# A decoder block and a second attention on 8 cores: scores computed once and transposed as probabilities on TensorE, two heads' values in one 32-column group, q instead of z in the last attention

### Which function is being tuned?

```python
# block, per batch element; tgt is [112, 256], src is [375, 256]
scale = C ** (-0.5)
x = layernorm(tgt, ln1_g, ln1_b)
q, k, v = heads(split(x @ sa_wqkv))
wei = q @ k.T * scale                              # [16, 112, 112]
wei = softmax(where(causal & ~padding, wei, -inf))
result = tgt + merge(wei @ v) @ sa_wproj + sa_bproj
xq, xs = layernorm(result, ln2_g, ln2_b), layernorm(src, ln2_g, ln2_b)
k2, v2 = heads(split(xs @ ed_wkv)); q2 = heads(xq @ ed_wq)
wei2 = softmax(q2 @ k2.T * scale)                  # [16, 112, 375]
result = result + merge(wei2 @ v2) @ ed_wproj + ed_bproj
h = relu(layernorm(tgt, ln3_g, ln3_b) @ ff_w1 + ff_b1)
result = result + (h @ ff_w2 + ff_b2)
# second attention ("L1"), one head of 256 channels, mask [112, 375]
q, k, v = result @ Wq.T + bq, src @ Wk.T + bk, src @ Wv.T + bv
scores = where(mask == 0, -1e9, q @ k.T)
out = softmax(scores) @ v + result
```

### Which lines change?

The change rewrites both attentions of the block and the last attention.

- Scores are computed once, as queries x keys, negated by the sign in the query mask `parity`; VectorE takes the row minimum. In the cross-attention ScalarE takes the exponential straight from PSUM and accumulates its row sums. In the self-attention VectorE subtracts the scores from the minimum into SBUF, ScalarE takes the exponential, VectorE sums.
- The probabilities are transposed on TensorE (`sa_PT`, `x_PT`: 16 transposes, and 48 in the cross-attention) and copied out by ScalarE or VectorE.
- The values of two heads lie in one 32-column group, each padded with zeros to 32 columns, and accumulate in one bank; the output is directly the transposed attention, and it is multiplied with the transposed reciprocals of the sums (`sa_R`, `x_R`). `pvT`, `nT` and `aT` fall away.
- The PSUM banks: three for scores (`ringS`), two for ScalarE's other tiles, two for VectorE's, one for the values.
- `ffn_dn` and the cross-attention's projection accumulate in one score bank, emptied once.
- The last attention projects the block's result with Wq (`q1`, after `x_r2`) instead of `z` ahead of time; its mask is added by a bfloat16 product (`l1_fill`); the exponential, its transposes and the output are cut in three and two parts.
- The order of steps, the order of loads and the split of the copies between ScalarE and VectorE are new; GpSimd keeps only the constants and the layer norm's power.

The diff, cut to its core:

```diff
 
 G1, B1, G3, B3, G2, B2, BQ, BK, BED, BF2 = range(10)
@@ -45,29 +44,37 @@
 
 
 
-
-
 STEPS = [s.strip() for s in """
...
-    x_aT 0, x_nT 3, ffn_dn 0, x_aT 1, z 1 0, x_half, x_proj, l1_b, l1_exp, l1_s, l1_r2, v1 0, v1 2, v1 1, l1_pT, l1_out""".split(",")]
-
-
...
-
-
-EITHER = ("k1", "z", "v1", "v2", "ffn_up", "ffn_dn", "k2", "xs_T", "sa_aT", "x_aT", "x_mxT", "l1_pT")
-TO_ACT = {n: 1 for n in ("x_T", "qka", "sa_mxT", "sa_aug", "ln2_T", "q2a", "x_st")}
-TO_DVE = {n: 1 for n in ("x_T", "ln2_T", "qkv", "v", "sa_pre", "sa_nT", "sa_proj", "q2v", "x_max", "x_nT", "x_half", "l1_b",
-                         "l1_r2", "l1_out")}
+    consts, warm 10, x_stats, warm 4, sa_pre 0, sa_pre 1, hide, sa_pre 2, x_hat, x_T, qkv, qka, y_stats, sa_exp 0,
+    v, sa_s 0 1 2, k1 0, sa_min 0, sa_pre 3, sa_exp 1, sa_s 3, sa_sub 0, sa_min 1, sa_min 2, sa_PT 0, sa_sub 1,
+    sa_sub 2, sa_exp 2, sa_min 3, k1 1, y_bias, sa_sub 3, sa_sum 0, sa_PT 1, sa_exp 3, sa_sum 1, sa_sum 2, sa_PT 2,
+    sa_sum 3, ffn_up 4, sa_rs, sa_PT 3, y_hat, ffn_up 6, ffn_up 7, sa_pv 0, sa_pv 1, sa_mul, sa_R, xs_T 1, xb,
+    ffn_up 0, xs_T 0, sa_proj, ln2_stats, k2 0, ln2_hat, k2 1, ln2_T, v2 2, q2a, x_exp 0 0, q2v, v2 0, x_s 0 0,
+    x_exp 0 1, x_exp 0 2, x_min 0 0, x_min 0 1, x_s 0 1, x_s 0 2, ffn_up 1, v2 1, x_min 0 2, ffn_up 5, ffn_up 2,
+    x_min 0 3, x_min 1 0, x_exp 0 3, x_s 0 3, x_s 1 0, x_min 1 1, x_s 1 1, x_exp 1 0, x_exp 1 1, x_exp 1 2,
+    x_PT 0 0, ffn_up 3, x_PT 0 2, x_min 1 2, x_s 1 2, x_min 1 3, x_s 1 3, x_PT 0 1, x_exp 1 3, x_PT 1 0, x_PT 0 3,
+    x_s 2 0, x_min 2 0, x_min 2 1, x_s 2 1, x_PT 1 2, x_exp 2 0, v1 2, x_rs 0, x_exp 2 1, x_PT 1 1, x_PT 1 3,
+    x_exp 2 2, x_s 2 2, x_min 2 2, x_min 2 3, x_min 3 0, masks, x_exp 2 3, x_exp 3 0, x_s 2 3, x_s 3 0, x_pv 0,
+    x_PT 2 0, x_PT 2 2, x_PT 2 1, x_min 3 1, x_PT 2 3, x_s 3 1, x_exp 3 1, x_min 3 2, x_exp 3 2, x_s 3 2, x_s 3 3,
+    x_exp 3 3, x_R 0, x_PT 3 0, x_pv 1, x_min 3 3, x_pv 2, x_rs 1, x_PT 3 2, x_PT 3 1, x_PT 3 3, ffn_dn 0, x_mul 0,
+    x_mul 1, x_pv 3, x_half, x_R 1, ffn_dn 1, x_r2, x_proj, v1 0, q1 0, q1 1, l1_fill, l1_exp 0, l1_exp 1, l1_min,
+    l1_s, l1_r2, v1 1, l1_exp 2, l1_pT 0, l1_rs, l1_pT 1, l1_pT 2, l1_out""".split(",")]
+
+
+BY_DVE = {"ffn_up 2", "ffn_up 4", "ffn_up 5", "ffn_up 6", "k2 0", "l1_pT 0", "q1 0", "q1 1", "sa_PT 1", "v1 1", "v1 2",
+          "v2 0", "v2 2", "x_PT 0 0", "x_PT 0 1", "x_PT 0 2", "x_PT 1 0", "x_PT 1 2", "x_PT 2 0", "x_PT 2 2",
+          "x_PT 3 2", "x_R 0", "xs_T 1"}
+
...
+PV_TILE = X_TILE + H
+R2_TILE = PV_TILE + 1
+L1_TILE = R2_TILE + 1
 
 
 def numbered(tiles, dve):
@@ -118,7 +125,7 @@
         x_in = sb("x_in", [T, C])
         y_in = sb("y_in", [P, NJ, C])
         yT = sb("yT_sb", [P, CC, J])
-        padu = sb("padu", [P, T], U8)
+        padu = sb("padu", [P, PADW], U8)
...
         half = sb("half", [P, 1])
-        ones = sb("ones", [P, T])
+        nbq = sb("nbq", [P, CC])
 
 
         stats = sb("stats", [P, 5, 6])
@@ -164,59 +171,53 @@
...
+                if kind == "sa_exp":
+                    act.wait_ge(s_emptied, g + 1)
+                    act.activation(sp_[:, g, :], sd[:, g, :, :].rearrange("t i s -> t (i s)"), ACT.Exp).then_inc(sexp_set, 1)
+                if kind == "sa_PT":
+                    act.copy(spT[:, g, :], tile(s)[0:T, 0:G * T]).then_inc(a_emptied, 1)
+                if kind == "sa_R":
+                    act.copy(R["sa"][:, :, :].rearrange("p c t -> p (c t)"), tile(s)[:, 0:CC * T]).then_inc(a_emptied, 1)
+                if kind == "x_exp":
+                    n = G * g + int(args[1])
+                    c, l = quad(g)
+                    act.wait_ge(xmin_set, n + 1)
+                    act.activation(xp[:, n, :], scores(X_TILE + n)[0:T, 0:J], ACT.Exp, bias=xmin[:, n:n + 1], scale=-1.0,
+                                   accum_out=per_head(total["x"])[:, c, int(args[1]), l:l + 1]).then_inc(s_emptied, 1)
+                if kind == "x_PT":
+                    act.copy(xpT[:, G * g + int(args[1]), :], tile(s)[0:JC, 0:NJ * T]).then_inc(a_emptied, 1)
...
-                if kind == "z":
-                    lo, hi = HALVES[int(args[1])]
-                    act.copy(zT[:, g, lo:hi], tile(s)[:, 0:hi - lo]).then_inc(a_emptied, 1)
                 if kind == "v1":
                     act.copy(v1[:, g, :], tile(s)[0:JC, 0:C]).then_inc(a_emptied, 1)
                 if kind == "ffn_up":
                     act.activation(hT[:, g, :], tile(s)[:, 0:T], ACT.Relu, bias=ffb1[:, g:g + 1]).then_inc(a_emptied, 1)
-                if kind == "ffn_dn":
+                if kind == "q1":
                     t = tile(s)
-                    act.wait_ge(bsum_set, 1)
...
+                       .then_inc(a_emptied, 1)
                 if kind == "l1_exp":
-                    act.wait_ge(l1neg_set, 1)
-                    act.activation(l1p[:, :], s2[:, :], ACT.Exp, bias=l1neg[:, :], accum_out=l1sum[:, :])\
-                       .then_inc(l1p_set, 1)
+                    act.wait_ge(l1min_set, 1)
+                    act.activation(l1p[:, JC * g:JC * g + JC], scores(L1_TILE)[0:T, JC * g:JC * g + JC], ACT.Exp,
...
+            def recip_of_sums(a, n, lo, hi):
+                dve.reciprocal(rs[a][:, lo:hi], total[a][:, lo:hi]).then_inc(rs_set[a], 1)
+                dve.wait_ge(rs_set[a], n)
+                dve.tensor_copy(rs_wide[a][:, lo:hi, :], rs[a][:, lo:hi].unsqueeze(2).to_broadcast([T, hi - lo, D]))\
+                   .then_inc(rs_wide_set[a], 1)
...
+                if kind == "sa_min":
+                    dve.wait_ge(s_filled, g + 1)
+                    dve.tensor_reduce(smin[:, g, :], scores(g)[0:T, 0:G * TW].rearrange("t (i s) -> t i s", i=G),
+                                      AX.X, ALU.min).then_inc(smin_set, 1)
+                if kind == "sa_sub":
+                    dve.wait_ge(smin_set, g + 1)
+                    dve.tensor_tensor(sd[:, g, :, :], smin[:, g, :].unsqueeze(2).to_broadcast([T, G, T]),
+                                      scores(g)[0:T, 0:G * TW].rearrange("t (i s) -> t i s", i=G)[:, :, 0:T],
+                                      ALU.subtract).then_inc(s_emptied, 1)
+                if kind == "sa_sum":
+                    dve.wait_ge(sexp_set, g + 1)
+                    dve.tensor_reduce(per_head(total["sa"])[:, :, g, :],
+                                      sp_[:, g, :].rearrange("t (c l s) -> t c l s", c=CC, l=2), AX.X, ALU.add)\
+                       .then_inc(stotal_set, 1)
...
+                if kind == "sa_mul":
+                    dve.wait_ge(pv_filled, 1)
+                    dve.wait_ge(*emptied("sa_R"))
+                    dve.tensor_tensor(aT["sa"][:, :, :].rearrange("p c t -> p (c t)"), pvb[:, 0:CC * T],
+                                      R["sa"][:, :, :].rearrange("p c t -> p (c t)"), ALU.mult).then_inc(aT_set["sa"], 1)
...
+                if kind == "x_min":
+                    n = G * g + int(args[1])
+                    dve.wait_ge(s_filled, X_TILE + n + 1)
+                    dve.tensor_reduce(xmin[:, n:n + 1], scores(X_TILE + n)[0:T, 0:J], AX.X, ALU.min).then_inc(xmin_set, 1)
+                if kind == "x_rs":
+                    dve.wait_ge(s_emptied, X_TILE + HL * (g + 1))
+                    recip_of_sums("x", g + 1, HL * g, HL * g + HL)
+                if kind == "x_mul":
+                    dve.wait_ge(*emptied(f"x_R {g}"))
+                    if g == 0:
+                        dve.wait_ge(pv_filled, 2)
+                        dve.tensor_tensor(aT["x"][:, 0, :], pvb[:, 0:T], R["x"][:, 0, :], ALU.mult).then_inc(aT_set["x"], 1)
+                    else:
+                        dve.wait_ge(s_filled, PV_TILE + 1)
+                        dve.tensor_tensor(aT["x"][:, 1, :], scores(PV_TILE)[:, 0:T], R["x"][:, 1, :], ALU.mult)\
+                           .then_inc(s_emptied, 1)
+                if kind == "x_r2":
+                    dve.wait_ge(s_filled, R2_TILE + 1)
+                    dve.wait_ge(bsum_set, 1)
+                    dve.tensor_tensor(r2T[:, :, :], scores(R2_TILE)[:, 0:CC * T].rearrange("p (c t) -> p c t", c=CC),
+                                      bsum[:, :].unsqueeze(2).to_broadcast([P, CC, T]), ALU.add).then_inc(s_emptied, 1)
...
+                if kind == "l1_min":
+                    dve.wait_ge(s_filled, L1_TILE + 1)
+                    dve.tensor_reduce(l1min[:, :], scores(L1_TILE)[0:T, 0:J], AX.X, ALU.min).then_inc(l1min_set, 1)
...
+                if kind == "l1_out":
+                    dve.wait_ge(l1rs_set, 1)
+                    dve.wait_ge(v_emptied, v_first["l1_r2"] + 1)
+                    for n in range(CC):
+                        dve.wait_ge(v_filled, v_first[s] + n + 1)
+                        lo, hi = P * n, P * n + P
+                        dve.scalar_tensor_tensor(out=result[:, lo:hi], in0=ringV[0:T, (v_first[s] + n) % VR, 0:P],
+                                                 scalar=l1rs[:, :], in1=r2b[:, lo:hi], op0=ALU.mult, op1=ALU.add)\
```

(173 more changed lines are left out.)

443 lines of the change are left out of this document (135 added, 308 removed).

### What did one profiled run look like?

The page is one execution under the profiler, slowest core; times in us unless marked ns, Lnnn a source line. Parts: engine busy times, 40 slices in busy tenths (PEclk is TensorE's granted clock), DMA queues, the critical chain, the costliest instruction groups (busy, mean ns, idle before and its releaser), DMA issues.

```text
span 70.2 us, 1572 instructions; the slowest of 8 cores (68.7 to 70.2 us)
## 1 busy us (share of the span) xinstructions
PE 63.8 (91%) x589; PEld 49.0 (70%) x589; DVE 34.0 (48%) x108; ACT 26.8 (38%) x69; POOL 12.7 (18%) x30
## 2 busy tenths in 40 slices
PE   3996979899999999999998999999999999999640
PEld 1332957487876868895956899788889599578510
DVE  1964493838922316662819745649204222258020
ACT  0803143936656350245444434647383301003400
POOL 5427405005000000300039993000000000000000
PEclk9999999999999999999999999999995599999999
DMA  0799999999998200000000000000000000000002
GB/s 2 151 158 286 302 310 327 286 344 357 359 294 312 102 5 9 0 0 5 0 0 0 0 9 0 0 0 9 0 0 0 0 0 0 0 9 0 0 0 65
DMA packets 2537, 6.50 MB, mean 93 GB/s; under 512 B 418, under 2 KB 754, under 8 KB 2274
## 3 DMA queue, kind: packets, MB, share of 16 engines
q1 hardware_dynamic: 2384, 6.39, 30.0%
q10 hardware_dynamic: 146, 0.01, 0.2%
HBM read 6.28 MB, written 0.11 MB: 91 GB/s over the span
## 4 chain that ended last, share of the span: by engine, by line
PE 82%; DVE 9%; issue 2%; POOL 1%; ACT 1%; DVEq 0%
PE ringA L656 10%; PE ringA L759 9%; PE pvb L680 7%; PE pvb L791 7%; PE ringV L656 7%; PE ringV L829 6%; PE ringV L884 6%; PE ringA L867 5%; PE ringV L867 2%; PE ringA L732 2%; PE ringV L932 2%; PE ringV L797 2%; PE ringV L913 2%; PE ringA L768 2%; DVE mx_sa L560 2%
## 5 line engine op out<-in xcount | busy, mean ns | idle before, releaser
L570 DVE TENSOR_REDUCE mx_x<-ringV 112x1 f32<-112x375 f32 x16 | 8.0, 541 | 5.1 <-PE ringV L829 5.1
L759 PE MATMUL ringA<-q2m,k2T 32*125 32x112 f32 x96 | 9.7, 280 | 0.0
L759 PEld LDWEIGHTS ringA<-q2m,k2T 32*125 32x125 f32 x96 | 8.8, 183 | 0.1
L400 ACT ACTIVATE pT_x<-ringA 125x336 f32<-125x336 f32 x16 | 7.0, 451 | 4.4 <-PE ringA L768 4.4
L829 PE MATMUL ringV<-k2T,q2m 32*112 32x375 f32 x32 | 7.4, 515 | 0.0
L680 PE MATMUL pvb<-warm 128*128 128x512 bf16 x14 | 5.1, 542 | 1.2 <-DVE warm L464 1.2
L300 POOL TENSOR_TENSOR rstd<-veps,half 112x1 f32<-112x1 f32 (+1 forms) x3 | 2.0, 669 | 16.6 <-DVE veps L451 16.6
L768 PE MATMUL ringA<-nmx,minus 32*125 32x336 bf16 x16 | 4.8, 301 | 0.0
L680 PEld LDWEIGHTS pvb<-warm 128*128 128x128 bf16 x14 | 1.8, 132 | 4.0 <-issue 2.5
L884 PE MATMUL ringV<-hT,w_sb 128*128 128x112 f32 x32 | 4.0, 280 | 0.1
L884 PEld LDWEIGHTS ringV<-hT,w_sb 128*128 128x128 f32 x32 | 3.7, 191 | 0.6 <-DVE attn_x L586 0.4
(11 more groups left out here) (177 smaller groups left out, 122.4 us busy)
## 6 DMA issues: line engine op xcount, KB each, us to landing
w_sb<-w SPq DMA_DIRECT2D x2, 1024.0 KB, 14.1
wqk_sb<-wqk SPq DMA_DIRECT2D x1, 512.0 KB, 5.6
wkv_sb<-wkv SPq DMA_DIRECT2D x1, 512.0 KB, 10.0
wproj_sb<-wproj SPq DMA_DIRECT2D x2, 256.0 KB, 13.1
wq_sb<-wq SPq DMA_DIRECT2D x2, 256.0 KB, 10.4
y_in<-y SPq DMA_DIRECT2D x1, 384.0 KB, 6.7
yT_sb<-yT SPq DMA_DIRECT2D x1, 375.0 KB, 8.6
wv_sb<-wv SPq DMA_DIRECT2D x1, 256.0 KB, 7.1
```

Of the source, the lines that this page charges most:

```text
L400: act.activation(pT["x"][:, G * g + int(args[1]), :], tile(s)[0:JC, 0:NJ * T], ACT.Exp, scale=SCALE)\
L570: dve.tensor_reduce(mx["x"][:, g, i:i + 1], tile(s)[0:T, 0:J], AX.X, ALU.max).then_inc(v_emptied, 1)
L759: mm(t[0:JC, T * j:T * j + T], k2T[rows, c, JC * j:JC * j + JC], q2m[rows, c, l, :], start=(j == 0), stop=False)
```

### How long did it take before?

| | before |
|---|---|
| median of 3 runs (lowest to highest) | 72.17 us (71.67 to 72.23) |
| the profiled execution's own time | 71.98 us |
| span of its slowest core (core 6) | 70.2 us |
| spans of the 8 cores | 68.7 to 70.2 us |
| PE busy | 63.8 us, 91% of the span, 589 instructions |
| PE weight loads busy | 49.0 us, 70% |
| VectorE (DVE) busy | 34.0 us, 48%, 108 instructions |
| ScalarE (ACT) busy | 26.8 us, 38%, 69 instructions |
| GpSimd (POOL) busy | 12.7 us, 18% |
| chain that ended last, by engine | PE 82%, DVE 9%, issue 2% |

### Faster or slower?

The edit saved 9.4% of the run time.

The kernel after takes 65.31 us (median of 4 runs, 65.23 to 65.49), beside 72.19 us of the kernel before on the same chip. The ratio is 0.9065, with a 95% interval of 0.9019 to 0.9112: 9.4% faster.

What follows compares the result with a forecast made beforehand. The prediction took TensorE to bound the kernel before, with the cross-attention becoming balanced after. From 72.2 us it took 6 us for the cross-attention and 2 us for the self-attention, added 1.5 us for latencies: 66.0 us, range 62.8 to 69.4.

Steps and rivals of the forecast that it cites:

- The term for the cross-attention: Cross-attention: the stage becomes balanced between TensorE and ScalarE and takes about 20 us instead of 26.
- the second set's share of the chain: Second scores on TensorE: removing them and their added maxima was priced by their chain lines, 9 us in all.
- The balance itself: Cross-attention: ScalarE has some 17 us of work, TensorE about as much, VectorE 12 us.
- nine to seven: Cross-attention copies: ScalarE takes nine of sixteen transposed tiles at about 0.45 us each, VectorE seven.
- The term for the self-attention: Self-attention: a longer VectorE chain (subtract, sum) eats part of TensorE's saving, and 2 us of it remain.
- The allowance of 1.5 us for latencies: Whole kernel: 1.5 us added for latencies between engines that TensorE no longer covers.
- The end: Last attention: loses about 0.5 us net to q1, which waits for the block's result, and gains about 0.5 us by finer parts.
- The rival, a clock at half in the cross-attention: Cross-attention: waits drop TensorE's clock to 1.2 GHz, its 16 us take 8 us longer, 74 us total; slower given 0.07.

### Why the prediction came out, and where its terms were wrong

The prediction was 66.0 us, and 65.31 us was measured. The mechanism was right; the closeness of the number is in part luck, since a term 4 us too large and several too small cancelled.

**What bounds the kernel.** The prediction took both kernels to go by TensorE's work, and the change as less of it. That held. Before, PE was busy for 63.8 of 70.2 us; after, for 58.5 of 63.6 us. The main cause of the 6.9 us is work taken off TensorE, shown by putting pieces of it back into the new kernel: the second self-attention scores cost it 3.6 us (68.94 us), the 16 instructions of z (the last attention's keys projected with Wq) 2.3 us (67.60 us). Each is close to the price of those instructions in a row, 3.5 and 2.5 us. The first price is not what the old kernel paid: there the second self-attention scores took 1.6 us of the chain, and leaving them out of the old kernel alone gave only 0.8 us (0.1 to 1.4). They were interleaved over different groups of 32 rows, and the put-back ones were not. The new kernel's own self-attention scores show what that does: 24 instructions over three groups took 1.01 us, eight in one group 0.96 us. So the pieces can't be added up to the whole.

**Where the time went.** On a core at full clock in both runs, the first product of the self-attention's projections came 1.3 us later than before; the way from it to the cross-attention's first score took 20.6 us instead of 25.4 us, 4.8 us less; the cross-attention took 1.8 us less and the stretch to the result 0.3 us less; the store took 0.3 us more. Not all of the 4.8 us belongs to the self-attention: the order of steps now puts half a tile of the last attention's keys more ahead of the cross-attention, but a quarter of z, one feed-forward tile and one tile of values less. By the pieces of the chain (0.63 us for half a tile of keys or a quarter of z, 0.45 us for a feed-forward tile, 0.88 us for a tile of values) that is 1.3 us less work there, which leaves 3.5 us.

**The later start was no term of the prediction.** The warming products took 5.70 us there instead of 4.75 us, and three products of the mask (0.58 us of the chain) now stand ahead of the input's transposes. Over the eight cores the projections began at 6.96 to 7.67 us in the old kernel and at 7.19 to 8.59 us in the new one, 0.7 us later on average; how long the warming products take varies from core to core in both kernels.

**The term for the cross-attention, 26 us to 20 us, was mis-sized.** It took 26.3 us and takes 24.5 us. Two steps failed.

First, the saving was taken as the second set's share of the chain, 6.4 us for its products and 1.3 us for the added maxima, against transposes at 0.107 us each. But products over different groups of 32 rows run side by side, and the first and second sets had been interleaved. With the second set gone, the remaining score products went from 4.1 to 5.6 us of the chain (waits hidden in it included). Leaving the second set out of the old kernel alone shows the same at full clock: up to the last transposed maxima it removed 4.2 us of the chain and brought 1.0 us, while the scores that stay rose to 6.1 us. Making all of them use the same 32 rows raised them to 11.2 us and the span of a core at full clock from 63.3 to 67.6 us; six instructions took 2.07 us instead of 0.84 us. The Trainium skill, page "TensorE: Matmul & The Clock Gate", section "Part 3: Packing small matmuls — row/col tiling", says that small products in distinct row groups run concurrently; this trace agrees, by 0.84 against 2.07 us. The Trainium skill, same page, section "Why this matters for your kernels", says that a single product over 32 rows takes as long as one over 128; the traces agree roughly, with 1.44 us for four instructions of 375 columns over the same 32 rows and 1.26 us for four over 128 rows. The transposes need all rows, and took 5.9 us of the chain with the waits hidden in them, where 5.1 us was the price by the instruction. So scores and transposes together are 11.6 us after and 11.8 us before: on this the change gained almost nothing. The 1.8 us come from what surrounds it: no transposed maxima (0.6 us), two transposes instead of the way back and forth (1.1 to 0.35 us of the chain), the products with the values (2.7 to 2.2 us) and shorter waits for VectorE and ScalarE (2.0 to 1.4 us). Against them stand the other products of the stage, whose share of the chain rose from 2.8 to 3.7 us: three quarters of z and half a tile of keys left it, but two tiles of values and a feed-forward tile came in, and two of the quarters of z had been done while the old chain went through VectorE.

Second, 20 us was the balance of the attention's own work, to which the stage's other products had to be added: the down projection alone is 4.2 us of the chain there, feed-forward tiles and two tiles of values 3.7 us, the attention's own projection 1.1 us. Without these 9 us the stage is 15.5 us on TensorE, about the 16 us that the prediction gave to it.

**The balance itself was foreseen and is there.** VectorE and ScalarE are busy for 6.8 and 5.9 of 8 us beside a full PE. Taking the minimum over 16 columns instead of 375, 6.0 us off VectorE, brought 1.2 us. Cutting two of three transposes, 3.4 us off PE, brought 1.3 us on the core that kept its clock. The copies were shared out eight to eight between ScalarE and VectorE, and not nine to seven as the prediction counted; that changes its sums by half a microsecond.

**The term for the self-attention, 2 us, was too small,** because the longer VectorE chain (subtract, sum) was thought to eat into PE's saving. It measured 3.5 us (4.8 us less the 1.3 us of moved work). VectorE is busy for 6.9 of 8 us there and still does not set the pace: the second scores put back, 3.5 us of TensorE's work, cost 3.6 us.

**The allowance of 1.5 us for latencies** between engines was not used up; about 1 us of it is found as hidden waits in the cross-attention.

**The end** was forecast as level, and gained 0.3 us to the result: q1 (the product of the block's result with Wq, which replaces z) put 0.9 us on the way, a tile of values moved ahead took 0.9 us off it, and the mask's bfloat16 product takes 0.16 us where a float32 product of 0.63 us stood. The work of z was taken from the earlier stages, a quarter of it ahead of the cross-attention and three quarters within it.

**The rival, a clock at half in the cross-attention,** did not come true in the new kernel (all cores at 0.993 to 1.000), but it was nearer than the 7% given to it suggests. The old kernel paid it: 1.1 us on its slowest core, which the new one gets back, a part of the gain that the prediction did not have. Its price was too low as well: 16 us of TensorE's work at half clock would take 16 us longer and not 8 us, unless only half of it is meant. Of eight edits, four met it, and all four medians were turned by it: 95.28 us with the second cross-attention scores put back, 67.85 us with fewer transposes, 79.01 us with all scores in the same 32 rows, 73.16 us for the old kernel with fewer products.

**Why the total was near (66.0 against 65.31 us).** The shortfall of some 4 us in the cross-attention and the later start were made up by the self-attention and the moved work, by the unused allowance and by the clock that the slowest core of the old kernel had lost. That these cancelled is luck.

What stays open: why the clock falls with PE recorded as busy all the time (the put-back scores), and how much of the gain is the new order of steps and loads, which no run changed by itself.

### What carries over to other kernels?

Price a group of small products by what the chain becomes without it, not by its share: products in different row groups overlap, and their neighbours grow dearer when they go. In a stage where TensorE is near full, sum all of its work there, the fillers too, before calling it short. When TensorE is relieved or fed with small products, look at the granted clock first: here an edit that removed 3.4 us of work cost 2.5 us, while the one core that kept its clock gained.

### What did the runs show of the hardware?

- Six instructions of 375 columns over 32 rows took 0.84 us over three row groups and 2.07 us in one.
- Twenty-four instructions of 112 columns over 32 rows took 1.01 us over three row groups, and eight took 0.96 us in one.
- The granted clock went from 2.4 to 1.2 GHz (1.00 to 0.50 in the rows) in the course of a window in which PE was busy for 2.52 of 4 us, with the old kernel's second scores left out, and after one with 3.62 of 4 us, with two of three transposes left out. The Trainium skill, page "TensorE: Matmul & The Clock Gate", section "Part 1: The HAM clock gate (the "warmup" mystery)", ties the lower clock to idling. With the second scores put into the new kernel PE was recorded as busy for 4.00 of 4 us in every window of the slowest core from 28 to 84 us, and the clock still fell at about 39 us and stayed at 0.50 until about 76 us. In that run the rows show no idling ahead of the fall and don't agree with that section; but the ends of matmuls are modelled in the profile, so whether TensorE idled between them stays open.
- The 14 warming products took 4.66 to 6.07 us on the eight cores of the new kernel and 4.69 to 5.74 us on those of the old, though both list the same instructions; on core 4 of the new kernel the normalized input, ready at 5.56 us, was first read by PE at 7.48 us.
